# A Mamba layer with experts on eight cores: the off-path work of the state loop reordered, and entry scans joined

## What was changed

Six things are changed. (1) The product dt*u of the deep windows and their inputs are made from step 10 on by GpSimd (they were at steps 14 to 19), the sum that gives the deep dt moves on VectorE from step 13 to 9, and the gating on GpSimd starts at step 12, not 11. (2) TensorE spreads gate2 and gate3 ahead of the sum of step 17 (19 and 20 before), and transposes the gates at step 15 (14 before). (3) GpSimd's products C*zs for the last state stand behind steps 24 and 25, one in each, instead of both behind step 21. (4) The window buffers are laid out by group with both halves side by side, and one entry scan goes over both halves for each group but the first; the group's first zero column cuts the halves apart as it does states. (5) Rows of B are spread three states ahead (two before), still into two banks, so TensorE waits at step k for the products of steps k+2 and k+3. (6) In a step the spread of B now stands ahead of the spreads of the gates.

```diff
-AHEAD = 2
+AHEAD = 3
...
-PE_AT = {... 'gatesT': 14, ...}
+PE_AT = {... 'gatesT': 15, ...}
 ACT_AT = {'window1': 5, 'logits': 4, 'silu': 5, 'x_dbl': 10, 'dt': 13, 'window2': 15, 'gelu': 17, 'gates': 18, 'gatesT': 19, 'window3': 20}
-PE_FIRST = {'gate0': 16, 'gate1': 16, 'gate2': 19, 'gate3': 20}
-DVE_AT = {'route': 5, 'dt': 13, 'asked': 29, 'gate': (18, 18, 20, 21)}
-POOL_AT = {'window1': 2, 'window2': 5, 'gating': 11, 'dt': 14, 'window3': (15, 16, 17, 18, 19)}
+PE_FIRST = {'gate0': 16, 'gate1': 16, 'gate2': 17, 'gate3': 17}
+DVE_AT = {'route': 5, 'dt': 9, 'asked': 29, 'gate': (18, 18, 20, 21)}
+POOL_AT = {'window1': 2, 'window2': 5, 'gating': 12, 'dt': 10, 'window3': (11, 13, 14, 16, 17), 'last_c': 24}
...
-        w_decay = sb("w_decay", [P, DC, WW])
-        w_input = sb("w_input", [P, DC, WW])
+        w_decay = sb("w_decay", [P, DC * WW])
+        w_input = sb("w_input", [P, DC * WW])
...
+        def both(buf, g):
+            return buf[:, DC * G_AT[g]:DC * G_AT[g + 1]].rearrange("p (h w) -> p h w", h=DC)
...
-                if k == 21:
+                h = k - POOL_AT["last_c"]
+                if 0 <= h < DC:
                     n = NS - 1
                     pool.wait_ge(C_in[n % C_SLOTS // PAIR], 16 * (n // C_SLOTS + 1))
                     pool.wait_ge(S["zs_done"], DC)
-                    for h in range(DC):
-                        pool.tensor_tensor(soft[:, h, :], zs[:, h, :], C_all[:, n % C_SLOTS, :], ALU.mult).then_inc(S["last_c_gate"], 1)
+                    pool.tensor_tensor(soft[:, h, :], zs[:, h, :], C_all[:, n % C_SLOTS, :], ALU.mult).then_inc(S["last_c_gate"], 1)
...
             def window_scan(g):
-                ahead, last = AT[GROUPS[g][0]], AT[GROUPS[g][-1]] + 1 + WIN[GROUPS[g][-1]]
-                for h in range(DC):
-                    dve.wait_ge(S["w_decay_done"], DC * g + h + 1)
-                    dve.wait_ge(S["w_input_done"], W_INPUTS[g] - (DC - 1 - h if g != DEEP else 0))
-                    dve.tensor_tensor_scan(w_decay[:, h, ahead:last], w_decay[:, h, ahead:last], w_input[:, h, ahead:last], 0.0,
+                if g == 0:
+                    for h in range(DC):
+                        dve.wait_ge(S["w_decay_done"], h + 1)
+                        dve.wait_ge(S["w_input_done"], h + 1)
+                        states = both(w_decay, 0)[:, h, :]
+                        dve.tensor_tensor_scan(states, states, both(w_input, 0)[:, h, :], 0.0, ALU.mult, ALU.add).then_inc(S["w_scanned"], 1)
+                else:
+                    dve.wait_ge(S["w_decay_done"], DC * (g + 1))
+                    dve.wait_ge(S["w_input_done"], W_INPUTS[g])
+                    states = w_decay[:, DC * G_AT[g]:DC * G_AT[g + 1]]
+                    dve.tensor_tensor_scan(states, states, w_input[:, DC * G_AT[g]:DC * G_AT[g + 1]], 0.0,
                                            ALU.mult, ALU.add).then_inc(S["w_scanned"], 1)
...
             for k in range(STEPS):
+                if k % DC == 0:
+                    for n in range(2, AHEAD) if k == 0 else ():
+                        spread_B(n)
+                    if k // DC + AHEAD < NS:
+                        spread_B(k // DC + AHEAD)
                 for item, at in PE_FIRST.items():
                     if at == k:
                         background(item, at)
-                if k % DC == 0:
-                    if k // DC + AHEAD < NS:
-                        spread_B(k // DC + AHEAD)
                 if k < STEPS - DC:
                     state_sum(k)
```

More of the change, by code:

```diff
@@ L60 @@
 WW = n
+G_AT = [AT[g[0]] for g in GROUPS] + [WW]
 BD_AT = {s: sum(WIN[:s]) for s in range(DEEP_STATES)}
@@ L104, in post @@
     return POST_ITEMS.index(item) + 1
-PE_AT = {'x_dbl': 2, 'dt0': 4, 'dt1': 4, 'ffn0': 7, 'ffn1': 8, 'ffn2': 10, 'ffn3': 10, 'shared': 10, 'gatesT': 14, 'experts': (21, 21, 21, 21), 'flag': 30}
+PE_AT = {'x_dbl': 2, 'dt0': 4, 'dt1': 4, 'ffn0': 7, 'ffn1': 8, 'ffn2': 10, 'ffn3': 10, 'shared': 10, 'gatesT': 15, 'experts': (21, 21, 21, 21), 'flag': 30}
 ACT_AT = {'window1': 5, 'logits': 4, 'silu': 5, 'x_dbl': 10, 'dt': 13, 'window2': 15, 'gelu': 17, 'gates': 18, 'gatesT': 19, 'window3': 20}
-PE_FIRST = {'gate0': 16, 'gate1': 16, 'gate2': 19, 'gate3': 20}
-DVE_AT = {'route': 5, 'dt': 13, 'asked': 29, 'gate': (18, 18, 20, 21)}
-POOL_AT = {'window1': 2, 'window2': 5, 'gating': 11, 'dt': 14, 'window3': (15, 16, 17, 18, 19)}
+PE_FIRST = {'gate0': 16, 'gate1': 16, 'gate2': 17, 'gate3': 17}
+DVE_AT = {'route': 5, 'dt': 9, 'asked': 29, 'gate': (18, 18, 20, 21)}
+POOL_AT = {'window1': 2, 'window2': 5, 'gating': 12, 'dt': 10, 'window3': (11, 13, 14, 16, 17), 'last_c': 24}
 DEEP_ROWS_AT = 4
@@ L229, in mamba_moe_kernel @@
         e_h, e_bu, e_B = slots(ring, 0), slots(ring, 4), slots(ring, 8)
-        dt_all, dtu_all = w_decay[:, :, 0:SEQ], w_input[:, :, 0:SEQ]
+        dt_all, dtu_all = (t[:, 0:DC * SEQ].rearrange("p (h t) -> p h t", h=DC) for t in (w_decay, w_input))
         e_C, e_hc = hc[:, 0, :], hc[:, 1, :]
@@ L271, in place @@
             return post_bank, S["post_filled"], S["post_drained"], post(item)
+        def both(buf, g):
+            return buf[:, DC * G_AT[g]:DC * G_AT[g + 1]].rearrange("p (h w) -> p h w", h=DC)
         def window(buf, h, s, ahead=0):
-            return buf[:, h, AT[s] + 1 - ahead:AT[s] + 1 + WIN[s]]
+            g = [n for n, states in enumerate(GROUPS) if s in states][0]
+            at = AT[s] - G_AT[g] + 1
+            return both(buf, g)[:, h, at - ahead:at + WIN[s]]
         def normed(tile):
@@ L284, in group_view @@
             w = 1 + WIN[g[0]]
-            return buf[:, h, AT[g[0]]:AT[g[0]] + len(g) * w].rearrange("p (s w) -> p s w", w=w)
+            return both(buf, GROUPS.index(g))[:, h, :].rearrange("p (s w) -> p s w", w=w)
         AGAIN = SEQ // T
@@ L562, in _ @@
             for buf in (w_decay, w_input):
-                for g in GROUPS[:NEAR_GROUPS]:
-                    w = 1 + WIN[g[0]]
-                    pool.memset(buf[:, :, AT[g[0]]:AT[g[0]] + len(g) * w].rearrange("p h (s w) -> p h s w", w=w)[:, :, :, 0:1], 0.0).then_inc(S["consts"], 1)
+                for g in range(NEAR_GROUPS):
+                    w = 1 + WIN[GROUPS[g][0]]
+                    pool.memset(both(buf, g).rearrange("p h (s w) -> p h s w", w=w)[:, :, :, 0:1], 0.0).then_inc(S["consts"], 1)
                 for s in GROUPS[DEEP]:
-                    pool.memset(buf[:, :, AT[s]:AT[s] + 1], 0.0).then_inc(S["consts"], 1)
+                    pool.memset(both(buf, DEEP)[:, :, AT[s] - G_AT[DEEP]:AT[s] - G_AT[DEEP] + 1], 0.0).then_inc(S["consts"], 1)
             pool.memset(gates[:, :, NE:NE + 1], 1.0).then_inc(S["consts"], 1)
@@ L586, in window_inputs @@
                         b = B_deep[:, BD_AT[s]:BD_AT[s] + WIN[s]].rearrange("p (a w) -> p a w", a=1)
-                        pool.tensor_tensor(w_input[:, :, AT[s] + 1:AT[s] + 1 + WIN[s]], w_dtu[:, :, win],
+                        at = AT[s] - G_AT[DEEP] + 1
+                        pool.tensor_tensor(both(w_input, DEEP)[:, :, at:at + WIN[s]], w_dtu[:, :, win],
                                            b.broadcast_to([P, DC, WIN[s]]), ALU.mult).then_inc(S["w_input_done"], 1)
@@ L738, in window_exponents @@
             def window_exponents():
-                act.wait_ge(S["w_scanned"], DC * len(GROUPS))
+                act.wait_ge(S["w_scanned"], DC + len(GROUPS) - 1)
                 for h in range(DC):
@@ L994, in scan @@
                 g = [n for n, g in enumerate(GROUPS) if s in g][0]
-                dve.wait_ge(S["w_scanned"], DC * g + h + 1)
+                dve.wait_ge(S["w_scanned"], h + 1 if g == 0 else DC + g)
                 dve.wait_ge(S["dA_done"], k + 1)
                 dve.wait_ge(S["bu_done"], k + 1)
-                enters = w_decay[:, h, AT[s] + WIN[s]:AT[s] + WIN[s] + 1]
+                enters = window(w_decay, h, s)[:, WIN[s] - 1:WIN[s]]
                 dve.tensor_tensor_scan(ring[:, k % RING, :], ring[:, k % RING, :], bu[h][:, :], enters,
```

## What the kernel has to compute

```python
xn = layernorm(x)
# Mamba: 256 inner channels, 16 states
u, z = split(xn @ W_in.T);  u = silu(causal_conv4(u) + conv_b)
dt_r, B, C = split(u @ W_x.T);  dt = softplus(dt_r @ W_dt.T + b_dt);  A = -exp(A_log)
for t: h = exp(dt[t] * A) * h + (dt[t] * u[t]) * B[t];  y[t] = sum_s(h * C[t])
mamba = ((y + u * D) * silu(z)) @ W_out.T
# experts: 8 of 64 hidden, the top 2 by sigmoid scores
gate = top2(sigmoid(xn @ gate_W) * route_scale), normalised
moe = sum_e gate[e] * (gelu(xn @ W1[e] + b1[e]) @ W2[e] + b2[e]) + gelu(xn @ Ws1 + bs1) @ Ws2 + bs2
out = x + mamba + moe
```

## Where the time went without the edit

| | |
|---|---|
| time, median of 3 runs | 118.37 us (118.28 to 118.53) |
| profiled execution, time | 118.08 us |
| its span, slowest core | 116.3 us (the cores: 113.0 to 116.3) |
| VectorE (DVE) busy | 96.4 us, 83% |
| TensorE (PE) matmuls busy | 93.0 us, 80% |
| GpSimd (POOL) busy | 73.1 us, 63% |
| ScalarE (ACT) busy | 72.2 us, 62% |

### One profiled run, no edit

How to read it: one execution, slowest core, us unless ns; L and a number is a source line. 1 busy time by engine, 2 the same in 40 slices (tenths; PEclk the granted TensorE clock), 3 DMA queues, 4 the chain that set the end, 5 groups by cost and what they waited for, 6 DMA issues and landing times.

```text
span 116.3 us, 1156 instructions; the slowest of 8 cores (113.0 to 116.3 us)
## 1 busy us (share of the span) xinstructions
PE 93.0 (80%) x261; PEld 40.7 (35%) x261; DVE 96.4 (83%) x154; ACT 72.2 (62%) x177; POOL 73.1 (63%) x102
## 2 busy tenths in 40 slices
PE   3999999898899499959597288981999339977960
PEld 2435444433443123413232042320459213322850
DVE  0463594858999999999999999986499999999950
ACT  1303409899999988999558038999700299991000
POOL 4160796545409989644879999999960086666400
PEclk9999599999999999999999855599769955899999
DMA  1884000009796000799960003100000000000011
GB/s 37 218 235 158 15 0 0 2 19 115 190 230 226 3 0 3 82 116 154 387 221 11 0 0 130 51 0 0 0 0 6 0 0 3 3 0 0 0 48 56
DMA packets 6071, 7.90 MB, mean 68 GB/s; under 512 B 2092, under 2 KB 3587, under 8 KB 6060
## 3 DMA queue, kind: packets, MB, share of 16 engines
q1 hardware_dynamic: 5752, 7.39, 26.7%
q10 hardware_dynamic: 308, 0.39, 1.1%
HBM read 7.47 MB, written 0.31 MB: 67 GB/s over the span
## 4 chain that ended last, share of the span: by engine, by line
issue 31%; DVE 29%; PE 19%; POOL 14%; ACT 4%; POOLq 0%; DVEq 0%
DVE ring L999 8%; DVE bu L980 8%; POOL hc L669 6%; DVE w_decay L989 5%; PE bu L1103 5%; POOL w_input L587 4%; PE bu L1061 4%; PE bu L1120 1%; DVE dt L947 1%; DVE x_tok L855 1%; PE pre_bank L1263 1%; POOL gates L608 1%; PE y L1184 1%; PE bu L1106 1%; ACT w_decay L734 1%
## 5 line engine op out<-in xcount | busy, mean ns | idle before, releaser
L1184 PE MATMUL y<-hc,early_s 128*128 128x512 f32 x60 | 38.5, 746 | 16.0 <-POOL hc L669 15.8
L669 POOL TENSOR_TENSOR hc<-ring,C_all 128x512 f32<-128x512 f32 x30 | 37.8, 1274 | 20.1 <-DVE ring L999 20.0
L999 DVE TENSOR_TENSOR_SCAN ring<-ring,w_decay,bu 128x512 f32<-128x512 f32 x32 | 39.5, 1257 | 0.1
L1184 PEld LDWEIGHTS y<-hc,early_s 128*128 128x128 f32 x60 | 12.3, 228 | 34.7 <-POOL hc L669 29.4
L750 ACT ACTIVATE ring<-dt,early_s 128x512 f32<-128x512 f32 x32 | 20.7, 709 | 0.0
L980 DVE TENSOR_TENSOR bu<-dtu,spread 128x512 f32<-128x512 f32 x32 | 20.3, 677 | 0.0
L743 ACT ACTIVATE w_input<-dt,early_s 128x76 f32<-128x76 f32 (+7 forms) x32 | 12.7, 398 | 8.6 <-DVE w_decay L989 8.6
L989 DVE TENSOR_TENSOR_SCAN w_decay<-w_decay,w_input 128x228 f32<-128x228 f32 (+3 forms) x8 | 12.5, 1602 | 0.0
L734 ACT ACTIVATE w_decay<-dt,early_s 128x56 f32<-128x56 f32 (+7 forms) x32 | 10.2, 399 | 0.0
L1103 PE MATMUL bu<-gates_c 128*88 128x352 f32 x10 | 6.2, 802 | 1.8 <-POOL one_col L537 1.8
L587 POOL TENSOR_TENSOR w_input<-w_dtu,B_deep 128x264 f32<-128x264 f32 (+4 forms) x5 | 7.5, 1494 | 0.0
(11 more groups left out here) (184 smaller groups left out, 146.0 us busy)
## 6 DMA issues: line engine op xcount, KB each, us to landing
C_all<-BC_rows SPq DMA_DIRECT2D x8, 512.0 KB, 9.5
late_s<-late SPq DMA_DIRECT2D x1, 704.0 KB
B_near<-BC_rows SPq DMA_DIRECT2D x1, 392.0 KB, 9.0
B_deep<-BC_rows SPq DMA_DIRECT2D x1, 300.0 KB, 5.5
x_tok<-x SPq DMA_DIRECT2D x1, 256.0 KB, 4.1
out<-x_tok SPq DMA_DIRECT2D x2, 128.0 KB, 2.7
B_near<-BC_rows SPq DMA_DIRECT2D x1, 224.0 KB, 5.6
early_s<-early ACTq DMA_DIRECT2D x1, 192.0 KB, 3.9
```

The costliest lines, as they stand in the source:

```text
L669: pool.tensor_tensor(hc[:, k % HC_SLOTS, :], ring[:, k % RING, :], C_all[:, n % C_SLOTS, :], ALU.mult).then_inc(S["hc_done"], 1)
L999: dve.tensor_tensor_scan(ring[:, k % RING, :], ring[:, k % RING, :], bu[h][:, :], enters, ALU.mult, ALU.add).then_inc(S["h_done"], 1)
L1184: pe.matmul(y[k % DC][:, :], ident, hc[:, k % HC_SLOTS, :], start=False, stop=False, skip_group_check=True).then_inc(S["hc_used"], 1)
```

## Expected

VectorE was taken to set the pace from step 10 to the end. Terms -2.7 - 0.2 + 0.8 + 1.6 + 0.3 gave -0.2 us; the likeliest case, somewhat better, was 117.9 us, between 116.6 and 118.9.

## Measured

The kernel now needs 1.3% less time.

| | before | changed |
|---|---|---|
| time, median | 118.34 us (118.28 to 118.53, 4 runs) | 116.93 us (116.23 to 118.08, 4 runs) |
| ratio | | 0.9866, 95% interval 0.9824 to 0.9909 |
| profiled execution, time | 118.08 us | 116.93 us |
| span, slowest core | 116.3 us (core 0) | 115.1 us (core 7) |
| VectorE busy | 96.4 us, 83% | 96.8 us, 84% |

Every ratio in this document is against the kernel before of the same session. The changed kernel itself was timed in the first session alone, where the kernel before took 118.34 us.

A forecast was written before the change was run, and what follows sets the result against it.

The forecast's parts named there:

- the step named first: TensorE's spreads of gate2 and gate3 ahead of step 17's sum: VectorE's waits of 0.64 and 2.04 us go, -2.7 us.
- The chain over the gating: GpSimd's last gating part ends about 3 us later, near 70.7 us instead of 67.9, delaying ScalarE's gate copies and deep decays.
- a wait of about 1.6 us for the decay of step 20: VectorE waits for step 20's decay, which comes near 79.3 us after ScalarE's 4.30 us of deep decays: +1.6 us.
- The wait of 0.8 us that it forecast at gate0: VectorE waits at gate0 because the transposed gates come near 73.6 us: +0.8 us.
- Joining the scans: Merging the entry scans of three groups on VectorE saves three instruction starts: -0.2 us.
- The step that failed first: VectorE's pair of deep entry scans takes 7.56 us, nearly all columns, so merging was given only 0.2 us.
- The step that failed second: Two C*zs products at steps 24 and 25 add 2.5 us to GpSimd; 0.3 us reaches the gating of y.
- B three states ahead: Spreading rows of B three states ahead takes no work off VectorE; no gain was counted.

## Afterwards

### Why the time fell in the forecast range, though several terms were wrong

The forecast was 117.9 us, with 116.6 to 118.9 as the range and faster as the likeliest; measured were 116.93 us, ratio 0.9866. So the forecast saw 0.4 us of gain, and 1.4 were measured. Below, a state's length is the time from its first product B\*dt\*u on VectorE to that of the next state, two steps later, as the median of the eight cores.

**The main cause is the step named first: TensorE spreads gate2 and gate3 ahead of the sum of step 17.** In the kernel before, these spreads stood behind sums of y that waited for GpSimd's products (2.48 us for the second), and VectorE waited for them. With that one edit in the kernel before, the state of steps 20 and 21 fell from 7.83 to 4.72 us, and the kernel took 115.35 us against 117.72 (ratio 0.9777, 0.9733 to 0.9821; four executions at 114.8 to 115.4 us, two at 117.1 and 117.6). The forecast had 2.7 us for it, from VectorE's two idle times of 0.64 and 2.04 us; 3.1 is what that state shows. By the median core's loop (74.20 us before, 71.94 with this edit alone, 73.47 with the whole change) everything else in the change together gives part of that back. The changed kernel without this step alone was not run.

**The chain over the gating came as forecast, in its size with some luck.** The forecast let the last gating part on GpSimd end near 70.7 us; it ended at 70.68, on another core than the one that the forecast counted from, and that core's loop started 0.6 us earlier. From the start of the loop the gating ended 3.3 us later than before, where about 3 were forecast, and in this lies a wait that the forecast did not name: one gating product of 32 columns took 1.51 us on GpSimd instead of 0.25, while VectorE ran an entry scan. The forecast foresaw a wait of about 1.6 us for the decay of step 20 behind ScalarE's deep decays; the trace has 1.46 us. With the deep work, the gating and the transposes of the gates put back at their old steps that wait went and the state of steps 20 and 21 took 4.72 us instead of 6.26. That move costs half of what the gate spreads win, and 0.8 us of it is won back in the deep scan (VectorE's entry scan of states 4 to 0 in step 22), which then finds GpSimd free. The wait of 0.8 us that it forecast at gate0 was 0.2 us (4.73 to 4.93 us for the state of steps 18 and 19): the transposed gates were there at 73.3 us, not 73.6, and VectorE came 0.4 us later than before.

**Joining the scans was sized right:** 0.2 us forecast, 0.15 measured. With the scans of three groups split again in the changed kernel each of the three states was 0.05 us longer, and the time was 116.99 us.

**The step that failed first: "7.56 us, nearly all of it columns".** The two deep scans were read as pure work. Their halves took 4.56 and 3.08 us for the same 1417 columns, and that asymmetry was the sign: the first stood 1.5 us behind GpSimd's two products C\*zs (made ahead for the last state), which began at 83.76 us and took 2.50 us while the scan was issued at 84.67. With these products moved to steps 24 and 25 and nothing else changed, the halves took 3.08 and 3.10 us. That is a gain of 1.4 us that the sum did not have.

**The step that failed second: 0.3 us for the products C\*zs at their new place, steps 24 and 25.** The place itself was foreseen (2.5 us more work for GpSimd, which has about 1 us free per state), but only the late sum of y was priced. GpSimd then ran its products of steps 26 to 29 in one piece (4.93 us), and VectorE's comparison of exponents behind step 29, an instruction of 32 columns, took 0.6 to 1.9 us instead of 0.3; where it got through early, VectorE could then wait for the sum (1.18 us on one core of the kernel before with these products moved). The median state of steps 28 and 29 grew by 0.95 us. In the time, gain and loss of the moved products cancel: the move alone took 117.98 us against 117.72, and the changed kernel with the products put back took 116.76, where the changed kernel had 116.93 in another session.

**A third term was missing:** the sum for the deep dt, put at step 9, ran into GpSimd's product of step 9 and took 1.92 us instead of 1.30. The states of steps 8 and 12 together grew from 10.50 to 11.22 us. Back at step 13 it took 1.29 us.

**B three states ahead gains nothing, as said, by the traces:** with rows of B spread two states ahead in the changed kernel every state but that of the comparison kept its length within 0.05 us. The time of 117.05 us comes from another session and does not decide it.

So, by the median core: gates -3.1, decay of step 20 and ScalarE's delay +1.5, gate0 +0.2, deep scan -1.4, dt +0.7, the end +0.95, small terms +0.15: -1.0 us, where the sum of the forecast had -0.2 and its time about -0.4. (The loop as a whole is 0.73 us shorter on the median core; the medians of the states don't add up to it, as the state of steps 28 and 29 has two lengths.) The terms that were missing (-1.4, +0.7, and +0.65 more at the end) nearly cancel by luck, which is why the total stayed in the range; most of the rest of the difference is the gate spreads, worth 0.4 us more, and gate0, 0.6 us less. What of the measured 1.4 us lies beyond the loop was not settled. On the slowest cores, which make the time, the loop took 74.20 us before and 74.05 with the change, so there the gain of the gate spreads had all but gone again, and most of the 1.2 us between their spans lies ahead of the loop and behind it.

The Trainium skill says, in SBUF — State Buffer, Who interferes with whom: "A DVE instruction with two SBUF inputs contends with a GpSimd instruction that reads SBUF", and the one that comes second stands still until the first is done. The traces agree for all three VectorE instructions named here, each with both inputs in SBUF: 4.56 against 3.08 us, 1.92 against 1.30, 1.86 against 0.30. They agree for the step scan too, which has an input in PSUM and kept its 1.26 us beside a busy GpSimd. They show besides that the wait can outlast the first instruction: GpSimd's next one can go ahead too, as told below.

### What to carry to other kernels

When equal instructions of one engine differ in length, as 4.56 and 3.08 us here, read what the other engine did in that time before counting the length as work; what was a wait inside the instruction shows in no idle column. Taking work off the path on a second engine is worth nothing if it lands beside another instruction that waits for that engine, so price the new place like the old one. And when a bundle of moves is planned, try its one move that ends a visible wait by itself: here it took 115.35 us against 117.72, a ratio of 0.9777 where the bundle had 0.9866. Look at every core before you believe such a gain, as on three of eight cores the loop was as long as before.

### What the runs showed of the hardware

A VectorE instruction that waits for GpSimd is not sure of its turn when GpSimd goes from one instruction to the next. In the changed kernel all cores run the same queue of products, and the comparison of exponents took one of two lengths, here on cores 0 and 7:

```profile
L900 DVE SCALAR_TENSOR_TENSOR asked<-exponent,early_s x1: 633/633/633, 102.5 to 102.5; 128x32 f32<-128x32 f32 x1
```

```profile
L900 DVE SCALAR_TENSOR_TENSOR asked<-exponent,early_s x1: 1862/1862/1862, 102.8 to 102.8; 128x32 f32<-128x32 f32 x1
```

The difference, 1.23 us, is one product of GpSimd: on four cores VectorE came in at the next gap, on the other four GpSimd's following product went first. What decides it is not shown. The mean granted TensorE clock does not sort the cores: the long one came at 0.935 (core 1) and at 0.808 (core 4), the short one at 0.921 (core 3) and at 0.805 (core 5). With only the spreads of gate2 and gate3 moved in the kernel before, the deep scan let three such gaps pass (7.68 us instead of 3.08) on three cores and came in earlier on five, and the loop took 71.5 us on some cores and 74.2 on others, where in the kernel before the loops of all cores lay between 73.98 and 74.36. The time being that of the slowest core, such a wait can cost more than its median.

The other way round it holds as well: of the two products C\*zs put back behind step 21 in the changed kernel, the second stood still until the 6 us scan was over (the pair spanned 8.29 us, 2.50 when alone).
